# A twelve-stage decoder: late weights loaded inside expert routing, the mask added by TensorE, and fill matmuls in the top-64 attention

**Profile.** How to read it: one execution, slowest core, us unless ns; L and a number is a source line. 1 busy time by engine, 2 the same in 40 slices (tenths; PEclk the granted TensorE clock), 3 DMA queues, 4 the chain that set the end, 5 groups by cost and what they waited for, 6 DMA issues and landing times. The chain is left out here.

```text
span 4125.0 us, 46540 instructions
## 1 busy us (share of the span) xinstructions
PE 3297.8 (80%) x17236; PEld 1650.3 (40%) x17236; DVE 2529.4 (61%) x3767; ACT 1505.3 (36%) x2293; POOL 992.3 (24%) x585
## 2 busy tenths in 40 slices
PE   5788888888767699579788689798688798688797
PEld 1222222222235476344345345245345255345345
DVE  1888888888967533555655555655544654645654
ACT  3444444444422233131533222443222443223442
POOL 1666666666610000020300030300020300210200
PEclk8888888888866699779668788678788678788677
DMA  1000000000000000300000200000200000200000
GB/s 48 1 0 12 1 1 12 1 1 1 1 4 2 14 18 17 115 1 1 1 1 1 86 1 1 0 1 1 86 1 1 1 1 1 86 1 1 1 1 11
DMA packets 21830, 54.83 MB, mean 13 GB/s; under 512 B 7358, under 2 KB 12961, under 8 KB 19566
## 3 DMA queue, kind: packets, MB, share of 16 engines
q1 hardware_dynamic: 21614, 51.97, 3.4%
HBM read 50.91 MB, written 1.05 MB: 13 GB/s over the span
## 5 line engine op out<-in xcount | busy, mean ns | idle before, releaser
L238 POOL TENSOR_TENSOR mamba_states<-mamba_states,mamba_c_of_state 128x1024 f32<-128x1024 f32 x256 | 601.3, 2353 | 394.9 <-DVE mamba_states L203 394.9
L203 DVE TENSOR_TENSOR_SCAN mamba_states<-mamba_da,bank 128x1024 f32<-128x1024 f32 x256 | 584.8, 2284 | 7.9
L285 ACT ACTIVATE mamba_da<-bank 128x1022 f32<-128x1022 f32 x256 | 261.5, 1022 | 572.8 <-PE bank L392 450.1
L380 PE MATMUL bank<-mamba_dtu,mamba_selectors 32*128 32x512 f32 x1024 | 377.9, 741 | 54.9 <-DVE mamba_states L203 54.9
L165 DVE TENSOR_TENSOR bank<-bank,mamba_b_of_state 128x1024 f32<-128x1024 f32 x256 | 311.7, 1218 | 153.2 <-PE bank L380 152.2
L392 PE MATMUL bank<-mamba_dt,mamba_a_of_state 32*128 32x512 f32 x1024 | 380.7, 736 | 3.7 <-ACT mamba_da L285 3.7
L2225 DVE SCALAR_TENSOR_TENSOR sa_exp<-bank,sa_exp 128x1024 f32<-128x1024 f32 (+3 forms) x128 | 105.2, 822 | 149.9 <-PE bank L1917 149.8
L808 POOL MEMSET x3context_t_three_times<- 128x9 f32 x4 | 0.4, 105 | 817.4 <-POOLq L2277 817.4
L380 PEld LDWEIGHTS bank<-mamba_dtu,mamba_selectors 32*128 32x128 f32 x1024 | 102.8, 209 | 214.1 <-DVE mamba_states L203 116.6
L2217 DVE TENSOR_SCALAR sa_won<-bank 128x1024 f16<-128x1024 f32 x128 | 153.8, 1219 | 48.6 <-PE bank L1858 48.4
L1560 DVE TENSOR_TENSOR lt_decayed<-bank,lt_decay 128x1024 f32<-128x1024 f32 (+3 forms) x128 | 104.9, 824 | 114.4 <-PE bank L1494 114.4
(11 more groups left out here) (480 smaller groups left out, 6822.8 us busy)
## 6 DMA issues: line engine op xcount, KB each, us to landing
lt_decay<-in_lt_decay SPq DMA_DIRECT2D x4, 4096.0 KB, 16.1
gm_w<-in_gm_w SPq DMA_DIRECT2D x8, 1024.0 KB, 5.8
moe_w<-in_moe_w SPq DMA_DIRECT2D x18, 256.0 KB, 2.7
lt_wq<-in_lt_wq SPq DMA_DIRECT2D x4, 1024.0 KB, 18.4
mamba_w_x_and_taps<-in_mamba_taps SPq DMA_DIRECT2D x4, 640.0 KB, 3.9
lt_rope<-in_lt_rope SPq DMA_DIRECT2D x4, 512.0 KB, 17.0
lt_wo<-in_lt_wo SPq DMA_DIRECT2D x4, 512.0 KB, 20.5
mamba_w<-in_mamba_w SPq DMA_DIRECT2D x4, 404.0 KB, 4.3
```

The lines of the kernel that those rows point to most:

```text
L203: v.tensor_tensor_scan(hs[:, g % RH, :, :].rearrange("p f s -> p (f s)"), dA[:, g % RD, :, :].rearrange("p f s -> p (f s)"), psU(g).rearra ...
L238: p.tensor_tensor(h, h, Cn[:, task % 2, None, :].broadcast_to([P, 2, S]), ALU.mult).then_inc(s["m_hc"], 1)
L285: a.activation(dA[:, i % RD, :, 1:S], psA[:, :, 1:S], ACT.Exp).then_inc(s["m_da"], 1)
L380: ins = t.matmul(psU(i)[:, j, :], sU[rows, q, :], dtu[rows, k % 2, f, :], start=True, stop=True)
```

**Old kernel.**

| | before |
|---|---|
| time, median of 3 (lowest to highest) | 4128.93 us (4125.3 to 4130.37) |
| the profiled execution's own time | 4126.82 us |
| its span in the profile | 4125.0 us |
| mean granted TensorE clock | 0.798 |
| TensorE matmul busy | 3297.8 us (80%) |
| VectorE busy | 2529.4 us (61%) |
| ScalarE busy | 1505.3 us (36%) |
| GpSimd busy | 992.3 us (24%) |

**Reference program.**

```python
# sublayer 1: masked cross-attention (the mask is an input, 4 x 512 x 77 int32)
scores = where(mask, q @ k.T * 8 ** -0.5, -1e9);  x = softmax(scores) @ v @ Wo
# sublayer 2: 8 experts, top 2 of softmax(x @ Wg), 512 hidden units, capacity 538
x = sum over the two of weight * (gelu(x @ W1[e] + b1[e]) @ W2[e] + b2[e])
# sublayers 7 and 10: cross-attention with biases
q, k, v = xq @ Wq.T + bq, ctx @ Wk.T + bk, ctx @ Wv.T + bv
x = softmax(q @ k.T * scale) @ v @ Wo.T (+ bo in sublayer 10)
# sublayer 9: causal attention that keeps, of each head's q, k and v, the largest
# feature by magnitude, and of each row of scores the 64 largest before the softmax
scores = where(causal, q @ k.T / sqrt(8), -inf);  keep = top_k(scores, 64)
x = softmax(where(keep, scores, -inf)) @ v @ wo.T
# sublayer 11: clip((x @ sign(W).T) * scale + bias, -100, 100)
```

**Patch.** The late constants are loaded by SyncE in the routing block of the experts, into buffers placed before it, and their casts move into the experts' layer norm. The experts' accumulator starts from x instead of zero, so the residual add goes; the sixteen normalisations are split between VectorE and ScalarE. The mask becomes a bf16 tile of 0 or -1e30 that TensorE adds to the scores through an identity matrix. The keys are masked by head directly from PSUM, without the eviction to SBUF. The value bias is added where the output of the heads is evicted instead of by five matmuls. In the top-64 attention, matmuls whose result is not used (`keep_busy`) stand ahead of some waits of TensorE. Each batch's output is stored in the last sublayer instead of all four at the end.

```diff
 cross_attention
-        kt = sb("k_t", [P, SK])
-            mf = sb("mask", [P, TB, SK])
-            pen = sb("penalty", [P, TB, SK])
+            pen = sb("penalty", [P, TB, SK], BF16)
+            ident16 = sb("identity16", [P, P], BF16)
...
-                        t.matmul(psS[g][:, 0:n], qt[:, c * P:(c + 1) * P],
+                        ins = t.matmul(psS[g][:, 0:n], qt[:, c * P:(c + 1) * P],
                                  kb[:, GH[g]:GH[g + 1], :].rearrange("p h n -> p (h n)"),
-                                 start=True, stop=True).then_inc(s["sc"], 1)
+                                 start=True, stop=not masked)
+                        if masked:
+                            t.wait_ge(s["pen"], 1)
+                            ins = t.matmul(psS[g][:, 0:n], ident16[:, :],
+                                           pen[:, c:c + 1, :].broadcast_to([P, GH[g + 1] - GH[g], SK]), start=False, stop=True)
+                        ins.then_inc(s["sc"], 1)
...
                         ins = t.matmul(out, cx[:, :, :].rearrange("p a n -> p (a n)")[:, at:at + P], wt[:, 2, :],
-                                       start=True, stop=not biased)
-                        if biased:
-                            ins = t.matmul(out, env.one_row[0:1, :], rows[0:1, 0, :], start=False, stop=True)
+                                       start=True, stop=True)
...
-                a.wait_ge(s["proj"], 1)
-                if biased:
-                    a.activation(kt[:, :], psS[0][:, 0:SK], ACT.Identity, bias=cols[:, 1:2]).then_inc(s["kt"], 1)
-                else:
-                    a.activation(kt[:, :], psS[0][:, 0:SK], ACT.Copy).then_inc(s["kt"], 1)
...
-                    a.activation(ot[:, c % 2, :], psO[:, 0:P], ACT.Copy).then_inc(s["ote"], 1)
+                    if biased:
+                        a.activation(ot[:, c % 2, :], psO[:, 0:P], ACT.Identity, bias=cols[:, 2:3]).then_inc(s["ote"], 1)
+                    else:
+                        a.activation(ot[:, c % 2, :], psO[:, 0:P], ACT.Copy).then_inc(s["ote"], 1)
...
-                v.wait_ge(s["kt"], 1)
-                v.tensor_tensor(kb[:, :, :], kt[:, None, :].broadcast_to([P, H, SK]),
-                                env.head_mask[:, :, None].broadcast_to([P, H, SK]), ALU.mult).then_inc(s["kb"], 1)
+                v.wait_ge(s["proj"], 1)
+                keys = psS[0][:, None, 0:SK].broadcast_to([P, H, SK])
+                own = env.head_mask[:, :, None].broadcast_to([P, H, SK])
+                if biased:
+                    v.scalar_tensor_tensor(out=kb[:, :, :], in0=keys, scalar=cols[:, 1:2], in1=own, op0=ALU.add,
+                                           op1=ALU.mult).then_inc(s["kb"], 1)
+                else:
+                    v.tensor_tensor(kb[:, :, :], keys, own, ALU.mult).then_inc(s["kb"], 1)
                 if masked:
+                    v.tensor_copy(ident16[:, :], env.ident[:, :])
                     v.wait_ge(s["mk"], 16)
-                    chain(v.tensor_scalar(mf[:, :, :], mi[:, :, :], 0.0, None, ALU.not_equal))
-                    chain(v.tensor_scalar(pen[:, :, :], mf[:, :, :], -1.0, 1e9 / scale, ALU.add, ALU.mult))
+                    v.tensor_scalar(pen[:, :, :], mi[:, :, :], 0.0, HIDDEN, ALU.is_equal, ALU.mult).then_inc(s["pen"], 1)
...
-                        if masked:
-                            m, q = (x[:, c:c + 1, :].broadcast_to([P, a1 - a0, SK]) for x in (mf, pen))
-                            chain(v.tensor_tensor(d, src, m, ALU.mult))
-                            chain(v.tensor_tensor(d, d, q, ALU.add))
-                            src = d
 moe
                 load_expert(sp, 0, 0, s["e_ahead"])
+                load_late(sp, env, staged)
                 sp.wait_ge(s["e_ahead"], 64)
...
-                v.memset(acc[:, :, :], 0.0)
+                v.tensor_copy(acc[:, :, :], X[:, :, :])
...
-            finish_layer_norm(block, X, acc, XT, st, mv, sd, rs, NT, env, s["e_chain"], s["e_var"], s["e_sd"], s["e_done"])
+            @block.vector
+            def _(v):
+                chain = Chain(v, s["e_chain"])
+                layer_norm_stats(v, chain, acc, st, mv, NT, s["e_var"])
+                v.wait_ge(env.late_loaded, 16 * (len(LATE_WEIGHTS) + len(staged)))
+                v.tensor_copy(env.sa_half[:, :], staged["sa_half"][:, :])
+                v.tensor_copy(env.la_sel16[:, :, :], staged["la_sel"][:, :, :])
+                v.tensor_copy(env.sa_counting[:, :, :], staged["sa_counting"][:, :, :])
+                v.wait_ge(s["e_sd"], 1)
+                chain(v.reciprocal(rs[:, :], sd[:, :]))
+                v.scalar_tensor_tensor(out=shift[:, :], in0=mv[:, :, 0], scalar=-1.0, in1=rs[:, :], op0=ALU.mult,
+                                       op1=ALU.mult).then_inc(s["e_rs"], 1)
+                for t in range(0, NT, 2):
+                    v.tensor_scalar(X[:, t, :], acc[:, t, :], mv[:, t, 0:1], rs[:, t:t + 1], ALU.subtract, ALU.mult)\
+                        .then_inc(s["e_done"], 1)
+            @block.scalar
+            def _(a):
+                a.activation(sd[:, 0:1], env.eps[:, 0:1], ACT.Sqrt).then_inc(s["e_done"], 1)
+                a.wait_ge(s["e_var"], 1)
+                a.wait_ge(s["e_done"], 1)
+                a.activation(sd[:, :], mv[:, :, 1], ACT.Sqrt, bias=env.eps[:, 0:1]).then_inc(s["e_sd"], 1)
+                a.wait_ge(s["e_rs"], 1)
+                for t in range(1, NT, 2):
+                    a.activation(X[:, t, :], acc[:, t, :], ACT.Identity, scale=rs[:, t:t + 1], bias=shift[:, t:t + 1])
...
+def load_late(sp, env, staged):
+    for name in LATE_WEIGHTS:
+        at = tuple(slice(None) for _ in env.w[name].shape)
+        sp.dma_start(env.w[name][at], env.d[name]).then_inc(env.late_loaded, 16)
+    for name, dst in staged.items():
+        at = tuple(slice(None) for _ in dst.shape)
+        sp.dma_start(dst[at], env.d[name]).then_inc(env.late_loaded, 16)
 sparse_attention, TensorE
                     if part == 2:
                         if m == 0:
+                            keep_busy(0, 12)
                             t.wait_ge(s["ed"], G)
...
+                def keep_busy(p, times):
+                    if p >= 1:
+                        t.wait_ge(s["se"], TB * p)
+                    for _ in range(times):
+                        t.matmul(ps[4][:, :], won[:, p % 3, 0, 0, 0, 0:P], won[:, p % 3, 1, 0, 0, :], start=True, stop=True)
                 def seen(m, i):
                     n = G * m + i
+                    if i >= 2:
+                        keep_busy(max(2 * m - 1, 0), 3)
...
                     for jt in range(TB):
+                        if more and jt:
+                            t.wait_ge(s["se"], TB * (2 * m + 1) + jt)
+                            t.matmul(ps[4][:, :], won[:, (2 * m + 1) % 3, 0, 0, 0, 0:P], won[:, (2 * m + 1) % 3, 1, 0, 0, :],
+                                     start=True, stop=True)
                         value(2 * m + 1, jt)
...
                     if more:
+                        keep_busy(2 * m + 2, 4)
                         before(m + 1)
 sign_linear
+            @block.sync
+            def _(sp):
+                sp.wait_ge(s["xn"], TB)
+                dst = env.out[bass.ds(b, 1), :, :].rearrange("o (c p) n -> p (o c) n", p=P)
+                sp.dma_start(dst, env.X[:, bass.ds(b * TB, TB), :]).then_inc(env.output_stored, 16)
 program
-                sp.dma_start(out.rearrange("b (c p) n -> p (b c) n", p=P), env.X[:, :, :]).then_inc(output_stored, 16)
-                sp.wait_ge(output_stored, 16)
+                sp.wait_ge(output_stored, 16 * B)
```

More of the change, by code:

```diff
@@ L635, in enter_batch @@
         nc.all_engine_barrier(sems_to_clear=s["numbers"])
[L638 to L642, removed]
 def cross_attention(nc, env, w, pre, b, scale, masked, biased, out_bias):
@@ L658, in cross_attention @@
     last = pre == "x0"
+    HIDDEN = -1e30
     X, XT, ps = w.X, w.XT, w.ps
@@ L674, in cross_attention @@
             mi = sb("mask_int", [P, TB, SK], I32)
-            mf = sb("mask", [P, TB, SK])
-            pen = sb("penalty", [P, TB, SK])
-        s = semaphores(nc, ctx, LN_SEMS + "proj empty cx kt q vb kb sc dd ex pt pte pv on ot ote y mk")
+            pen = sb("penalty", [P, TB, SK], BF16)
+            ident16 = sb("identity16", [P, P], BF16)
+        s = semaphores(nc, ctx, LN_SEMS + "proj empty cx q vb kb sc dd ex pt pte pv on ot ote y mk pen")
         psS, psT, psV, psO, psY = ps[0:3], ps[3:5], ps[5], ps[6], ps[7]
@@ L745, in project @@
                     if out_bias:
-                        ins = t.matmul(psY[:, c * P:(c + 1) * P], env.one_row[0:1, :], rows[0:1, 1, :],
+                        ins = t.matmul(psY[:, c * P:(c + 1) * P], env.one_row[0:1, :], rows[0:1, :],
                                        start=False, stop=True)
@@ L885, in load_common @@
         if pre != "x0":
-            env.columns[pre] = sb(pre + "_cols", [P, 2])
+            env.columns[pre] = sb(pre + "_cols", [P, 3])
```

(37 more changed lines are left out.)

**Outcome.** Run time went down by 2.4%.

| | before | after |
|---|---|---|
| time, median (lowest to highest) | 4129.47 us (4125.3 to 4130.37) | 4029.7 us (4026.23 to 4032.76) |
| ratio, 95% interval | | 0.976 (0.9743 to 0.9777) |
| the profiled execution's span | 4125.0 us | 4029.9 us |
| mean granted TensorE clock | 0.798 | 0.824 |

A forecast was written before the change was run, and what follows sets the result against it. The prediction took VectorE to set the masked cross-attention's pace and its evictions to bind in the top-64 attention too. Terms 21 + 32 + 16 + 7 = 76 us gave 4053 us, 4005 to 4090 us eight times in ten.

The forecast's parts named there:

- The late load: Between experts and batch loop: 16.80 us wait, 2.29 us residual add, about half of 4.19 us normalisation go; 21 us once.
- The mask: Masked cross-attention: about 57 us of VectorE passes go, TensorE gets 48 mask matmuls and nears binding; 32 us counted.
- The fills: Top-64 attention: closing TensorE's waits gives perhaps 8 us a batch, less 3 to 4 us for overlong fills; 16 us.
- The value bias: Biased cross-attentions: the value bias hides under VectorE's work, so removing its matmuls gives next to nothing.
- The key eviction and the store: Twelve dropped key evictions, about 0.4 us each (an estimate), and the smaller last store give 7 us together.
- The slower case that was named: Top-64 fills all on the path, no clock held, add 107 us; only 28 us come off: 4208 us; slower 0.02.

**Why the prediction was right, and where a step failed.**

The kernel went from 4129.47 us to 4029.7 us, ratio 0.976 (0.9743 to 0.9777). The forecast was 4053 us, between 4005 and 4090. Four parts of the change make the gain: the mask moved off VectorE (32 us when put back alone), the value bias moved into an eviction (36 us when put back alone; 26 us in the stages of its trace), the late load under the experts' routing (21.7 us of its stage, by the two traces), and the fill matmuls (19 us when taken out alone). Two of them were priced rightly, one came out near its price by luck, as two errors cancelled, and one was put at nothing.

1. The late load. Forecast: 21 us, for the 16.80 us wait, the residual add and half of the normalisation. The experts' stage went from 298.9 to 277.2 us, 21.7 us less, and the wait is gone from the trace. Right, as far as the traces tell: the stage took 276.8 to 280.8 us in the traces of the variants, which do not touch it, and this part was not undone in a run of its own.

2. The mask. Forecast: 57 us of VectorE's passes go, 32 us reach the end, because TensorE gets mask matmuls and comes near to binding. The stage fell by 34.7 us, and with VectorE's passes back it took 234.9 us, as before. The size was right; the reason held for a quarter at most. With no mask matmuls at all the stage fell by another 5.5 us, 0.11 us a matmul, while each shows 0.37 us (median) on TensorE; against other traces with the same mask matmuls it fell by only 2.4 us. TensorE is busy for 156 of the stage's 200 us, so what remains is probably a chunk's chain of dependent steps, not a full engine.

3. The fills. Forecast: 8 us a batch from the clock, less 3 to 4 us for fills that outlast their waits, 16 us in all. Measured: 19 us, but not in that way. The top-64 attention itself gained 14.1 us in the last batch (243.8 us at a granted clock of 0.82 with fills, 257.9 us at 0.71 without), net of whatever the fills cost. The cross-attention behind it then took 52.4 us at 0.65 instead of 45.3 us at 0.81. So the stage's gain was taken at less than a third of its size, and the 7.1 us that the next stage gives back was not foreseen. The forecast took a held clock to be worth some 4 us of a group of heads, from the difference of the first and second group before the change, since VectorE's evictions would bind. They limited it less: with the fills taken out the first group took 49.0 us and with them 39.3 us, and the groups that looked fast before gained as well (38.5 and 39.8 us, against 41.4 and 41.3 us before).

   The Trainium skill, "TensorE: Matmul & The Clock Gate", Part 1 (the HAM clock gate), says of the gate that "the default state is throttled, and activity releases the throttle". The trace agrees for the stage with the fills: the sixteen matmuls that took 1.89 us after a wait before the change take 1.07 us after the filled one, in three batches of four. The later stage shows that the level found at a stage's start is not settled by that stage: its first query projection took 2.00 us with fills ahead of it, in three batches of four, and 1.07 us without, in all four, though that stage's own instructions are the same.

4. The value bias. Forecast: it hides under VectorE's work and gives next to nothing. This is the step that failed, a term put at nothing: it measured 26 to 36 us, more than the whole 23 us between forecast and time. The bias matmuls stood in TensorE's queue between the value projection and the scores of the second chunk. They stretched that piece from 2.04 us to 4.05 us, past the moment at which VectorE had freed the scores' banks, so TensorE and not VectorE then set when the scores began, and VectorE, under whose work they were to hide, stood idle for 2.27 us waiting for them. The first biased cross-attention with its shared experts takes 66.9 us a batch with them and 63.3 to 63.6 us without; with only these matmuls put back the kernel took 4062.59 us, ratio 0.9847 (0.983 to 0.9863). Of these 3.3 us a batch 2.0 us are the queue; 1.3 us are a lower granted clock in the fourth chunk's scores (3.57 against 2.24 us). The second biased cross-attention gained from the same cut: with the fills ahead of it, it takes 55.8 us with the bias matmuls (granted clock 0.67) and 52.4 us without (0.65) in three batches of four. Without the fills it takes 45.3 us (0.81), against 51.3 us before (0.73), a difference that is in part the clock's. What the cut gave there the fills take back, and so the time of this stage shows next to nothing (205.2 to 203.0 us over four batches).

5. The key eviction and the store. Forecast: 7 us together, 0.4 us for each of twelve evictions. Neither gave anything. Each eviction of the keys takes 0.33 us in the trace where it was put back, but with the key eviction back the ratio was 0.9754 (0.9738 to 0.9771), because the scores wait for the queries' eviction, which ends later; with one store at the end it was 0.976 (0.9747 to 0.9774).

6. What was lost. The last sublayer with the change of batch is 6.4 us longer over four batches: VectorE idles 7.4 to 8.0 us before the next batch's first copy instead of 3.9 to 4.5 us. The store was suspected; without it the wait was still 6.2 to 6.9 us, and in the variant that masks on VectorE it was 4.7 to 4.9 us with the store. What goes with it in the traces is a second round of instruction loading within the wait: three transfers in the short waits, six in all 18 long ones. That this is the cause is argued and not shown, and why the changed code needs the second round stays open. So does which of the dependent steps sets the pace of the masked attention now.

The slower case that was named, all fills on the path with no clock held, did not occur: the fills' stage became shorter and not longer.

**What to carry to other kernels.**

An instruction that looks hidden behind another engine is hidden only if what stands behind it in its own queue is not needed first; look at the next instruction of the same engine, and at whether it starts on a release or straight after. Work that only keeps a clock up has to be judged over the stages that follow as well: here half of the 14 us won in one stage was paid in the next. A saving on the engine that sets the pace is a ceiling: 57 us of VectorE's work became 35 us of time without any other engine being full.

**What the runs showed of the hardware.**

The same cross-attention, instruction for instruction, took 45.3 us or 52.4 us by the granted clock that it ran at (0.81 or 0.65), and which one it was went with what the stage before it had done: its first query projection ran at the higher level (1.07 us) in all eight batches of the two kernels without fills (the one before the change, and the changed one with its fills taken out), and at the lower one (2.00 us) in three of the four batches of the changed kernel. One batch in four went the other way with the same program: 251.7 us and 46.0 us for the two stages instead of 243.9 and 52.3 us. A bias matmul with a single row in float32 took 0.48 us at the higher level, as long as the projection beside it with 128 rows (0.49 us). A change of batch cost VectorE between 3.9 and 8.2 us of idle time from one variant to another, though its instructions there are the same in all variants but the store; the waits up to 4.9 us held one round of instruction transfers, those from 6.2 us on two.
